# Two heads per 32-column tile in the mixing of a narrow attention, two back transposes for four, and a new order of steps

## The chip, the cores and the metric

The kernel runs on one core of a Trainium2 chip. The metric is the device time of one launch in microseconds. The five engines of the core work at once: TensorE (PE) multiplies and transposes and writes PSUM, VectorE (DVE) and ScalarE (ACT) read PSUM and compute, GpSimd (POOL) computes on SBUF alone, and SyncE (SP) issues the transfers. Each runs its instructions in the order in which the program gives them and waits on semaphores.

## The reference

Sixteen sequences of 128 tokens with 128 features pass through two decoder layers. A second input gives each sequence 120 context rows of 96 features. Six blocks follow one another, each behind a layer normalization and added to its input:

```python
x = x + attention_0(norm(x))      # 16 heads of 8, causal, linear position bias
x = x + cross_0(norm(x), ctx)     # 16 heads of 8 over the context, then a two-layer MLP
x = x + experts_0(norm(x))        # softmax router, best 2 of 16 experts + a shared one, three rescaled sums
x = x + attention_1(norm(x))      # 16 heads of 8, causal, probabilities scaled by a gate per key side token
x = x + cross_1(norm(x), ctx)     # 16 heads of 64 over the context
x = x + experts_1(norm(x))        # best 1 of 4 experts, then a layer normalization
```

In each attention, for head `h` with its slices of queries, keys and values:

```python
probs = softmax(q_h @ k_h.T * scale + bias_or_mask)
out[:, h] = probs @ v_h
```

The change concerns the product `probs @ v_h` of the three attentions with heads of 8 (the "narrow" ones, called a0, a1 and a2 in the code).

## The kernel before

**Samples and slots.** One sequence is a sample `n`, 0 to 15. It lives in slot `s = n % 4`; each slot has its own buffers and two PSUM banks of 512 fp32 columns, `b[s][0]` and `b[s][1]` (together `banks[s]`). So four samples are in work at a time, and a slot takes its next sample when it has finished the last. Four samples make a round, and there are four rounds.

**Steps.** Each engine has, for every sample, a dictionary of named steps in a fixed order: `x0.flip`, `a0.proj`, `a0.scores0` and so on for PE; `a0.exp0`, `a0.raw0` for ACT; `a0.shift0`, `a0.norm` for DVE; `x0.norm`, `e.step0` for POOL. Steps of different engines are tied by semaphores of the slot (`ev[...]`). How the four samples' steps are interleaved on an engine is told by a string of digits in the table `ORDER`: the function `walk` reads it digit by digit, and each digit names the slot whose next step is issued. PE's string has 1024 digits, ACT's 704, DVE's 720, POOL's 240. An engine never departs from it, so a step that waits holds back all that stand behind it.

**A narrow attention** treats its 16 heads in two halves of eight. For one half:

1. `scores` (L815, with bias L820 and mask L823): queries by keys, 128 rows by 8 x 128 (a1: 8 x 120) columns over both banks of the slot.
2. `shift` on DVE (L572, L573): row maxima, subtracted, into `big`.
3. `flip_scores` on PE (L832): eight transposes back to PSUM.
4. `exps` on ACT (L389): exp of all 1024 columns into `probs`, which is a part of `big`.
5. `mix` on PE (L841): eight products. The value columns of a head, eight of them and one column of ones for the sum, stand in a tile `v_ones` (`vv` in the code) of `VW = 32` columns per head, the other 23 being zeros. A product with 32 weight columns uses a quarter of TensorE's columns, and head `4i + j` of the half writes partitions 32j to 32j+31 of bank `i`. So four heads fill a bank's first 128 columns, and a half leaves its result in both banks.
6. `o_raw` on ACT (L394): copies both banks' 128 columns to `oraw`, a part of `extra`.

After the second half `o_back` (L848) transposes the four 128x128 pieces of `oraw` back to PSUM, `o_norm` on DVE (L581, L582) divides each head's eight columns by its sum, `o_flip` (L853) transposes the result, and the output projection follows (L867).

**Around it** stand the projections (L782 to L798), the experts (PE steps `e.h1a` to `e.outB`, L906, L923, L937, L945), the wide attention (steps `l.*`, L954 to L998) and the last expert block (`f.*`, L1008 to L1025, L875). Between the experts and the third narrow attention a sample passes `e.out`, three rescalings and the normalizations `x3.norm` and `x4.norm`, back and forth between DVE and POOL, before PE's step `x4.flip` can run. ACT computes exp (L389, L422, L374), silu (L426, L431) and gelu (L475) with tables that it loads when the family of functions changes.

## Time and profile before

| what | value |
|---|---|
| median of three runs | 1029.66 us (1027.06 to 1030.0) |
| the profiled execution | 1027.05 us |
| its span, first to last instruction | 1025.2 us |
| TensorE busy | 967.7 us, 94% of the span, 8688 matmul instructions |
| VectorE busy | 692.2 us, 68% |
| ScalarE busy | 413.8 us, 40% |
| GpSimd busy | 302.0 us, 29% |
| mean granted TensorE clock | 0.984 |

Busy time is the union of an engine's instructions. The ends of matmuls are modelled and overlap the next one's start, so the time from one start to the next is what an instruction takes in PE's queue. A matmul of fp32 data is two instructions in the trace, a transpose one. PEld is the load of a matmul's weights, which runs beside the matmuls.

### The profile page before, as it was taken

The numbers are of one execution on the slowest core, as the hardware profiler recorded it, in microseconds if no ns is written. First come the engines' busy times: TensorE is split into PE (matmuls) and PEld (weight loads), VectorE is DVE, ScalarE is ACT, GpSimd is POOL, SyncE is SP. The second block draws the span as 40 slices with busy tenths as digits, with TensorE's granted clock in tenths as the row PEclk, the third lists the DMA queues.
The fourth block names the chain that finished last, engine by engine and source line by source line (L and its number), as shares of the span: only waits on it lengthen the run. The fifth ranks groups of instructions, "written<-read, shape, count | busy, mean of one in ns | idle before, by whom it ended". The sixth has DMA issues, their size and how long they took to land.

```text
span 1025.2 us, 21129 instructions
## 1 busy us (share of the span) xinstructions
PE 967.7 (94%) x8688; PEld 782.5 (76%) x8688; DVE 692.2 (68%) x1992; ACT 413.8 (40%) x836; POOL 302.0 (29%) x580
## 2 busy tenths in 40 slices
PE   6999898999999999899999999899999989989997
PEld 3568884799766897589966699558995669946996
DVE  5886887664477688866367677776636766887642
ACT  2447304433345732443334561343333455143331
POOL 4112153103611226121541113611063112451125
PEclk9999999999999999999999999899999999999999
DMA  6300000000000000000000000000000000000000
GB/s 188 152 7 2 2 3 6 2 1 1 11 7 6 2 1 6 3 2 1 4 9 9 4 2 2 8 1 2 1 7 7 1 1 2 2 1 2 2 2 11
DMA packets 7712, 12.29 MB, mean 12 GB/s; under 512 B 2272, under 2 KB 6496, under 8 KB 7136
## 3 DMA queue, kind: packets, MB, share of 16 engines
q1 hardware_dynamic: 7616, 10.95, 3.3%
q8 instruction: 68, 1.11, 0.5%
q14 instruction: 28, 0.23, 0.1%
HBM read 9.89 MB, written 1.05 MB: 11 GB/s over the span
## 4 chain that ended last, share of the span: by engine, by line
PE 76%; DVE 10%; POOL 6%; ACT 5%; issue 2%; POOLq 0%; DVEq 0%; ACTq 0%
PE banks L832 10%; PE banks L815 8%; PE banks L945 6%; PE banks L906 5%; PE banks L990 4%; PE banks L841 4%; PE banks L875 4%; PE banks L980 3%; PE banks L954 3%; PE banks L1023 3%; PE banks L823 3%; PE banks L968 3%; DVE big L573 3%; DVE top L572 3%; PE banks L937 3%
## 5 line engine op out<-in xcount | busy, mean ns | idle before, releaser
L572 DVE TENSOR_REDUCE top<-banks 128x8 f32<-128x960 f32 (+1 forms) x128 | 151.8, 1186 | 90.8 <-PE banks L823 40.4
L311 POOL TENSOR_TENSOR rstd<-mean_var,powers 128x1 f32<-128x1 f32 x128 | 24.6, 192 | 510.7 <-DVE mean_var L547 510.6
L389 ACT ACTIVATE big<-banks 120x1024 f32<-120x1024 f32 (+1 forms) x128 | 130.2, 1022 | 107.4 <-PE banks L832 106.9
L573 DVE TENSOR_TENSOR big<-banks,top 128x960 f32<-128x960 f32 (+1 forms) x128 | 152.5, 1191 | 4.4
L832 PE MATMUL banks<-const,big 128*120 128x128 f32 (+1 forms) x1024 | 135.8, 277 | 3.9 <-DVE big L573 3.3
L832 PEld LDWEIGHTS banks<-const,big 128*120 128x120 f32 (+1 forms) x1024 | 114.6, 141 | 17.6 <-DVE big L573 9.9
L815 PE MATMUL banks<-extra,q_heads 32*128 32x512 f32 (+1 forms) x384 | 105.6, 642 | 5.5 <-ACT v_ones L383 2.3
L312 POOL TENSOR_TENSOR rstd<-rstd,powers 128x1 f32<-128x1 f32 x128 | 73.1, 571 | 10.0
L906 PEld LDWEIGHTS banks<-xT,weights 128*128 128x128 f32 x512 | 68.5, 195 | 2.2
L906 PE MATMUL banks<-xT,weights 128*128 128x128 f32 x512 | 68.5, 278 | 0.0
L841 PE MATMUL banks<-big,v_ones 128*32 128x128 f32 (+1 forms) x1536 | 60.8, 278 | 8.2 <-ACT big L389 8.0
L945 PE MATMUL banks<-weights,big 128*128 128x128 f32 x512 | 66.1, 287 | 0.0
L1023 PE MATMUL banks<-big,weights 128*128 128x128 f32 x512 | 65.8, 282 | 0.0
L945 PEld LDWEIGHTS banks<-weights,big 128*128 128x128 f32 x512 | 63.2, 201 | 0.1
L1023 PEld LDWEIGHTS banks<-big,weights 128*128 128x128 f32 x512 | 62.2, 192 | 0.7
L990 PE MATMUL banks<-lv,big 120*128 120x65 f32 x512 | 61.3, 274 | 0.0
L875 PE MATMUL banks<-weights,big 128*128 128x128 f32 x448 | 59.6, 279 | 1.8 <-ACT big L475 0.9
L394 ACT ACTIVATE extra<-banks 128x256 f32<-128x256 f32 x96 | 36.5, 382 | 59.9 <-PE banks L841 59.5
L990 PEld LDWEIGHTS banks<-lv,big 120*128 120x128 f32 x512 | 59.4, 192 | 0.8
L369 ACT ACTIVATE xT<-banks 128x128 f32<-128x128 f32 x80 | 22.0, 276 | 94.0 <-PE banks L776 93.6
L841 PEld LDWEIGHTS banks<-big,v_ones 128*32 128x32 f32 (+1 forms) x1536 | 36.4, 109 | 29.7 <-ACT big L389 17.1
L875 PEld LDWEIGHTS banks<-weights,big 128*128 128x128 f32 x448 | 53.9, 192 | 4.3 <-ACT big L475 3.0
(189 smaller groups left out, 1823.1 us busy)
## 6 DMA issues: line engine op xcount, KB each, us to landing
weights<-weights_dram SPq DMA_DIRECT2D x1, 2048.0 KB, 16.5
weights<-weights_dram SPq DMA_DIRECT2D x1, 1801.0 KB, 10.7
weights<-weights_dram SPq DMA_DIRECT2D x1, 1410.0 KB, 19.6
x_in<-x_dram SPq DMA_DIRECT2D x16, 64.0 KB, 1.9
out_dram<-xl SPq DMA_DIRECT2D x16, 64.0 KB, 1.5
raw_rows<-rows_dram SPq DMA_DIRECT2D x3, 256.2 KB, 5.7
ctx_in<-ctx_dram SPq DMA_DIRECT2D x16, 45.5 KB
const<-c_dram SPq DMA_DIRECT2D x1, 512.0 KB, 11.5
```

Of the source, the lines that this page charges most:

```text
L312: link(pool.tensor_tensor(rstd[s][:, 0:1], rstd[s][:, 1:2], minus_half, ALU.pow))
L389: act.activation(probs[s][0:keys, :], banks[s][0:keys, :], ACT.Exp, scale=scale)\
L572: link(dve.tensor_reduce(largest, sc, AX.X, ALU.max))
L573: dve.tensor_tensor(shifted[s][:, 0:8 * keys].rearrange("p (i j t) -> p i j t", i=2, j=4), sc, largest.unsqueeze(3).to_broadcast([128, 2, ...
L815: last = pe.matmul(b[s][i][:, 0:4 * keys], qq[s][rows_, :], kx[s][rows_, 0:4 * keys], start=True, stop=(a == 1))
L832: last = pe.transpose(b[s][i][0:keys, T * j:T * j + T], shifted[s][:, at:at + keys], ident)
L841: last = pe.matmul(b[s][i][VW * j:VW * j + VW, 0:T], vv[s][0:keys, VW * h:VW * h + VW], probs[s][0:keys, T * (4 * i + j):T * (4 * i + j) + ...
L875: pe.matmul(b[s][1][:, 384:512], src[s][:, 128 * c:128 * c + 128], weight[:, 128 * c:128 * c + 128], start=(c == 0), stop=False)
L906: last = pe.matmul(b[s][j][:, 128 * c:128 * c + 128], w(2, name)[:, at:at + 128], xT[s][:, :], start=False, stop=(c == 3))
L945: pe.matmul(to, kept[s][:, 1024 * j + 128 * c:1024 * j + 128 * c + 128], w(2, "w2")[:, 128 * c:128 * c + 128], start=(c == 0), stop=False)
L990: last = pe.matmul(b[s][e][:, (LHD + 1) * c:(LHD + 1) * c + LHD + 1], probs[s][0:C, 512 * e + T * c:512 * e + T * c + T], lv[s][0:C, (LHD ...
L1023: pe.matmul(to, w(5, "w1")[:, FI * e + 128 * c:FI * e + 128 * c + 128], fT[s][:, T * e:T * e + T], start=(e == 0), stop=False)
```

## The change

`mix` puts two heads into one 32-column tile. Head `2j` and head `2j + 1` of a half both write partitions 32j to 32j+31 of the first bank. For the odd head the weights are read from 16 columns before its tile of `v_ones`, so that 16 columns of zeros come first and its values and ones land in the tile's upper half. The even head's product starts the sum, the odd head's is added. A half now leaves its result in 128 columns of one bank. `o_raw` copies 128 columns instead of 256, `o_back` makes two transposes for the four before, and `o_norm` reads 16 heads at a distance of 16 columns.

```diff
 def o_raw(a, half):
     act.wait_ge(ev[f"mixed{a}"][s], nth(n, f"mixed{a}", half))
-    act.activation(oraw[s][:, 256 * half:256 * half + 256].rearrange("p (i t) -> p i t", i=2),
-                   banks[s][:, :].rearrange("p (i t) -> p i t", i=2)[:, :, 0:T], ACT.Copy)\
+    act.activation(oraw[s][:, T * half:T * half + T], b[s][0][:, 0:T], ACT.Copy)\
         .then_inc(ev[f"oraw{a}"][s], 1)
...
 def o_norm(a):
-    o4 = b[s][0].rearrange("p (h d) -> p h d", d=VW)
+    o4 = b[s][0][:, 0:2 * T].rearrange("p (h d) -> p h d", d=VW // 2)
...
 def mix(a, keys, half):
     pe.wait_ge(ev[f"probs{a}"][s], nth(n, f"probs{a}", half))
-    for i in range(2):
+    for r in range(2):
         for j in range(4):
-            h = 8 * half + 4 * i + j
-            last = pe.matmul(b[s][i][VW * j:VW * j + VW, 0:T], vv[s][0:keys, VW * h:VW * h + VW],
-                             probs[s][0:keys, T * (4 * i + j):T * (4 * i + j) + T], start=True, stop=True)
+            h = 8 * half + 2 * j + r
+            last = pe.matmul(b[s][0][VW * j:VW * j + VW, 0:T],
+                             vv[s][0:keys, VW * h - VW // 2 * r:VW * h - VW // 2 * r + VW],
+                             probs[s][0:keys, T * (2 * j + r):T * (2 * j + r) + T], start=(r == 0), stop=(r == 1))
     last.then_inc(ev[f"mixed{a}"][s], 1)
...
 def o_back(a):
     pe.wait_ge(ev[f"oraw{a}"][s], nth(n, f"oraw{a}", 1))
-    for i in range(4):
+    for i in range(2):
         last = pe.transpose(b[s][0][:, 128 * i:128 * i + 128], oraw[s][:, T * i:T * i + T], ident)
```

The table `ORDER` is written anew for all four engines. The steps and their number stay, and so do the waits of each. The first line of POOL's string, of 108 digits, shows the kind of it:

```diff
-        "021301230123001000021112302321321213323301230011232000312112233301230123000101021102301232132123233301230011"
...
+        "012301230123000010010112112221232323333301230012100023111322233301230120300000101111212122322332333301230012"
```

Behind line 394 the changed kernel's lines have numbers one lower, up to the mixing; from L848 on they are the same again. Three places of the order follow. The digit behind a buffer's name is its slot.

**First place, PE in round one, the end of the experts.** `v_ones` products are the mixing, `L961` is the value projection of the wide attention, `L945`/`L947` an expert output, `L815` scores, and `L776` with `xn` a flip of normalized input. Before:

```order
L947 MATMUL banks3<-row_parts,masksT3 128x128
L954 MATMUL banks2<-ctx_in2,weights4 128x120 x8
L961 MATMUL banks0<-weights4,ctx_in0 120x512 x2
L961 MATMUL banks2<-weights4,ctx_in2 120x512 x2
L961 MATMUL banks1<-weights4,ctx_in1 120x512 x2
L954 MATMUL banks3<-ctx_in3,weights4 128x120 x8
L776 MATMUL banks0<-const32,xn0 128x128
L782 MATMUL banks0<-xT0,weights3 128x128
L783 MATMUL banks0<-xT0,weights3 128x128
L788 MATMUL banks0<-weights3,xT0 128x130
L789 MATMUL banks0<-row_parts,const16 128x130
L961 MATMUL banks3<-weights4,ctx_in3 120x512 x2
```

The changed kernel (its L814 and L822 are scores and mask, its L775 the flip, its L831 the transposes of scores):

```order
L814 MATMUL banks0<-extra0,q_heads0 128x512 x2
L822 MATMUL banks0<-const16 128x512 x2
L945 MATMUL banks3<-weights2,big3 128x128 x8
L947 MATMUL banks3<-row_parts,masksT3 128x128
L775 MATMUL banks1<-const32,xn1 128x128
L945 MATMUL banks3<-weights2,big3 128x128 x8
L947 MATMUL banks3<-row_parts,masksT3 128x128
L831 MATMUL banks0<-const32,big0 128x128 x8
L781 MATMUL banks1<-xT1,weights3 128x128
L782 MATMUL banks1<-xT1,weights3 128x128
L787 MATMUL banks1<-weights3,xT1 128x130
L788 MATMUL banks1<-row_parts,const16 128x130
```

Before, the expert output of slot 3 (the first row) is the last of all, and what follows is the wide projections and the first flips. In the changed kernel the scores of slot 0's third attention stand ahead of both expert outputs of slot 3, and its score transposes ahead of the projections of slots 2 and 3. From the last expert output of slot 3 to that slot's own flip there are 27 rows in either program.

**Second place, ACT at the end of round one.** L475 (now L474) is the gelu of the last expert block, L389 the exp, L369 a copy of a flip, L470/L471 (now L469/L470) copies for the experts, L376 and L383 query and value copies. Before:

```order
L475 ACTIVATE big3<-banks3 128x512
L369 ACTIVATE xT1<-banks1 128x128
L369 ACTIVATE xT2<-banks2 128x128
L376 ACTIVATE q_heads1<-banks1 128x128
L383 ACTIVATE v_ones1<-banks1 128x16x8
L389 ACT_TABLE_LOAD
L389 ACTIVATE big0<-banks0 128x1024
L376 ACTIVATE q_heads2<-banks2 128x128
L383 ACTIVATE v_ones2<-banks2 128x16x8
L394 ACTIVATE extra0<-banks0 128x256
L389 ACTIVATE big1<-banks1 128x1024
```

The changed kernel:

```order
L474 ACTIVATE big2<-banks2 128x512
L369 ACTIVATE xT1<-banks1 128x128
L389 ACT_TABLE_LOAD
L389 ACTIVATE big0<-banks0 128x1024
L376 ACTIVATE q_heads1<-banks1 128x128
...
L469 ACTIVATE big3<-banks3 128x512
L470 ACTIVATE masksT3<-banks3 128x128
L369 ACTIVATE xT2<-banks2 128x128
L474 ACT_TABLE_LOAD
L474 ACTIVATE big3<-banks3 128x512
L376 ACTIVATE q_heads2<-banks2 128x128
L383 ACTIVATE v_ones2<-banks2 128x16x8
L389 ACT_TABLE_LOAD
L389 ACTIVATE big1<-banks1 128x1024
```

Before, all four gelus of the round come first and one table load precedes the first exp of the next. In the changed kernel slot 0's exp of the next round stands ahead of slot 3's gelu, and each change of function has a load of its own. Over the whole program ACT has 36 table loads before and 48 now.

**Third place, PE, the first back transposes of the program.** L841 (now L840) is the mixing, L848 the back transposes, L832 (L831) transposes of scores, L853 the flip of the result. Before:

```order
L841 MATMUL banks0<-big0,v_ones0 32x128 x8
L841 MATMUL banks2<-big2,v_ones2 32x128 x8
L848 MATMUL banks0<-const32,extra0 128x128 x4
L832 MATMUL banks1<-const32,big1 128x128 x8
L853 MATMUL banks0<-const32,xn0 128x128
L815 MATMUL banks2<-extra2,q_heads2 128x512 x2
```

The changed kernel:

```order
L840 MATMUL banks3<-big3,v_ones3 32x128 x8
L840 MATMUL banks0<-big0,v_ones0 32x128 x8
L831 MATMUL banks1<-const32,big1 128x128 x8
L848 MATMUL banks0<-const32,extra0 128x128 x2
L814 MATMUL banks3<-extra3,q_heads3 128x512 x2
```

The group of back transposes has two in place of four, and one step of another sample, the transposes of scores of slot 1, stands between the mixing and it.

## Rows read from the trace of the kernel before

**Rows 1.** The page: span, busy times, the chain that ended last by engine.

```profile
span 1025.2 us, 21129 instructions
...
PE 967.7 (94%) x8688; PEld 782.5 (76%) x8688; DVE 692.2 (68%) x1992; ACT 413.8 (40%) x836; POOL 302.0 (29%) x580
...
PE 76%; DVE 10%; POOL 6%; ACT 5%; issue 2%; POOLq 0%; DVEq 0%; ACTq 0%
```

**Rows 2.** Busy time in stretches: start:end, length, per engine, granted clock, DMA share, GB/s.

```profile
0.00:25.00 25.00, 15.13 (x84) 9.25 (x84) 13.54 (x30) 5.15 (x15) 10.80 (x32) 1.00 0.60 180
125.00:150.00 25.00, 25.00 (x205) 23.43 (x204) 19.43 (x87) 3.41 (x9) 11.29 (x22) 0.93 0.01 2
150.00:175.00 25.00, 20.69 (x115) 11.94 (x113) 19.58 (x62) 10.98 (x23) 12.45 (x24) 0.93 0.03 8
400.00:425.00 25.00, 22.05 (x149) 13.16 (x149) 21.32 (x60) 11.91 (x24) 10.56 (x20) 1.00 0.03 7
650.00:675.00 25.00, 22.02 (x125) 11.95 (x124) 19.34 (x59) 11.21 (x21) 12.14 (x23) 0.86 0.03 8
900.00:925.00 25.00, 21.97 (x137) 11.58 (x135) 21.13 (x67) 11.86 (x25) 11.33 (x21) 1.00 0.00 1
1000.00:1025.20 25.20, 17.87 (x156) 16.73 (x154) 5.33 (x30) 4.07 (x11) 15.09 (x29) 0.91 0.04 11
```

**Rows 3.** Groups by line on PE: busy, mean ns, idle before, releaser.

```profile
L841 PE MATMUL banks<-big,v_ones 128*32 128x128 f32 (+1 forms) x1536 | 60.8, 278 | 8.2 <-ACT big L389 8.0
...
L848 PE MATMUL banks<-const,extra 128*128 128x128 f32 x192 | 30.3, 282 | 2.6 <-ACT extra L394 2.2
```

**Rows 4.** PE in order of time, 45.8 to 48 us: start, duration, operation.

```profile
45.82 0.64 PE L841 MATMUL banks<-big,v_ones 128*32 128x128 f32 x16
46.40 1.09 PE L832 MATMUL banks<-const,big 128*128 128x128 f32 x8
47.33 0.60 PE L848 MATMUL banks<-const,extra 128*128 128x128 f32 x4
47.76 0.38 PE L797 MATMUL banks<-ctx_in,weights 97*128 97x120 f32 x2
```

**Rows 5.** Groups by line on ACT: two copies out of PSUM.

```profile
L394 ACT ACTIVATE extra<-banks 128x256 f32<-128x256 f32 x96 | 36.5, 382 | 59.9 <-PE banks L841 59.5
...
L407 ACT ACTIVATE xT<-banks 128x128 f32<-128x128 f32 x48 | 13.1, 275 | 25.3 <-PE banks L853 25.2
```

**Rows 6.** What PE waited for: us in total, times, longest us.

```profile
PE banks L841 <- ACT big L389: 8.0, 15, 1.1
...
PE banks L848 <- ACT extra L394: 2.2, 6, 0.5
PE banks L815 <- ACT extra L394: 2.0, 5, 0.5
```

**Rows 7.** Groups on ACT: table loads.

```profile
L426 ACT ACT_TABLE_LOAD x14 | 18.0, 1283 | 0.2
...
L422 ACT ACT_TABLE_LOAD x9 | 11.5, 1283 | 0.2
...
L374 ACT ACT_TABLE_LOAD x4 | 5.1, 1283 | 0.1
...
L369 ACT ACT_TABLE_LOAD x1 | 1.3, 1283 | 0.7 <-PEq L1212 0.7
```

**Rows 8.** ACT in order of time around one table load.

```profile
83.48 0.28 ACT L369 ACTIVATE xT<-banks 128x128 f32<-128x128 f32 x1 [0.31 <-PE banks L776]
83.77 1.28 ACT L426 ACT_TABLE_LOAD   x1
85.07 0.37 ACT L426 ACTIVATE extra<-banks,weights 128x128 f32<-128x128 f32 x1
```

**Rows 9.** PE in order of time, 139.5 to 144 us.

```profile
139.29 0.70 PE L937 MATMUL banks<-const,big 128*128 128x2 f32 x5
...
140.13 3.61 PE L945 MATMUL banks<-weights,big 128*128 128x128 f32 x16
```

More of the change, by code:

```diff
@@ L95 @@
     "pool":
[L96 to L98 removed]
+        "012301230123000010010112112221232323333301230012100023111322233301230120300000101111212122322332333301230012"
+        "102003111322233301230120300001010111211222322323333301230012100023111322233301230120300001001111212122322323"
@@ L99 @@
+        "333301230012132310120233",
     "act":
[L100 to L103 removed]
@@ new lines @@
+        "01031330201321301232312130201230302130213201123211323233",
+    "dve":
+        "021031023123012031000211223120331320312031200311220003310012101221301202213330120200010003310311121311202221"
+        "320223123330323313020031301230110322210331002132021332112231000233011130221201233321302100301120122321032310"
+        "332100321100012230110010120132220133010320020001302312333111031201123122232223213330323313020031301230110232"
+        "210330012103221332112231002330011130122201233321032100301120221321032130332100321100122030010120110132212033"
+        "012020032103330012031113103211012322232223213330323313020031301230110232213301002130212332112231000233011103"
+        "221120233321032100310120221321032133023100321100102230011012010132202133012000230130032301211133120113021322"
+        "232223213330323313020031301231100232210330012103221332112231003321312233",
```

42 lines of the change are left out of this document (16 added, 26 removed).

## The prediction

> **What bounds the kernel now.** I read the page first [rows 1]. TensorE is busy for 967.7 of 1025.2 us, VectorE for 692.2, ScalarE for 413.8, and the chain that ended last runs on PE for 76% of the span. Tensor instructions are the bound, but not everywhere: a quarter of the chain passes through DVE, POOL, ACT and issue.
>
> Then I asked where PE is idle, by stretches of 25 us with the granted clock beside them [rows 2]. The stretch 0 to 25 us leaves 9.87 us idle (loads, first statistics) and the last 25.2 us leave 7.33 us (the closing normalizations on POOL). Between them the same place returns in each round of four samples: the four stretches that begin at 150, 400, 650 and 900 us, in which the samples leave the experts and enter the third attention, show PE at 20.69, 22.05, 22.02 and 21.97 of 25 us, so 4.31 + 2.95 + 2.98 + 3.03 = 13.3 us idle. VectorE is at 19.3 to 21.3 of 25 there. All the rest of the span holds the remaining 27 us of idle time, in small pieces. A microsecond of PE work removed is therefore worth nearly a microsecond, a little less where DVE sets the pace.
>
> **The back transposes.** Each of the 48 narrow attentions (16 samples, three attentions) now transposes four 128-column tiles back and will transpose two. That removes 2 x 48 = 96 PE instructions. The group's row says 30.3 us for 192, 158 ns each [rows 3], and 96 x 0.158 = 15.1 us is the ceiling. It overstates the edit: part of it is the fixed tail of each group, which two transposes have as well as four. The timeline gives the true step [rows 4]: four back transposes start at 47.33 and the next operation starts at 47.76, so 0.43 us for four, 0.108 each; the eight score transposes ahead of them run from 46.40 to 47.33, 0.116 each. So 96 x 0.108 = 10.4 us of PE's queue goes. The share of it that reaches the end lies between PE's share of the chain, 76% (7.9 us), and all of it. I take 0.85, halfway between 76% and PE's 94% of busy time: **-8.8 us**.
>
> **The mixing.** The number of matmuls stays at eight per half (each is two instructions in the trace, 1536 in all [rows 3]), with the same 32 weight columns and the same 128 moving columns. What changes is that the second four add into the tile that the first four wrote, instead of starting in the other bank, and that the weights of the odd head are read from 16 columns earlier, where the tile holds zeros. Each of today's matmuls already consists of two instructions that write one tile one behind the other, and 16 of them take 0.58 us from 45.82 to the next start at 46.40 [rows 4]. An addition onto a tile written four matmuls ago is milder than that, so I put it at nothing. The bound from above is that the second four wait out one whole matmul of the first, 278 ns by the group's mean [rows 3]: 96 halves x 0.278 = 26.7 us. That is a rival below.
>
> **The copy between them.** ScalarE copies 128 columns instead of 256. The row of now is 382 ns, and the nearest copy of 128x128 costs 275 ns [rows 5]: 0.107 us less for each of 96, 10.3 us of ACT. Most lies beside other PE work, since ACT is 40% busy. What PE visibly waits for this copy is 2.2 us at 6 places ahead of the back transposes and 2.0 us at 5 places ahead of the second scores [rows 6]. At 11 places x 0.107 that is **-1.2 us**; if it shortened nothing visible it would be 0, if all 4.2 us went it would be 4.2. The normalization on DVE reads the same 16 sums and 128 values as before, from half the columns: nothing.
>
> **The order, first part: function tables.** This is what speaks against the change. ScalarE loads a table each time its function family changes, 36 loads now, 1283 ns each [rows 7]: 14, 9 and 1 by three lines and 4 by each of three more, of which one is shown (14 + 9 + 1 + 12); in its timeline the load starts at 83.77 and the next activation at 85.07, so 1.30 us in ACT's queue [rows 8]. The order of ACT that the changed kernel builds has 48. Some of the 12 new ones are shown in the second place of the order above: the closing gelu of one sample and the first exp of the next round's samples now alternate. The exps stand directly ahead of PE's mixing, and that is the wait of PE on ACT that the trace shows most, 8.0 us at 15 places [rows 6]. 12 x 1.30 = 15.6 us is the ceiling, nothing is the floor (ACT idle for 60% of the span, and other samples' matmuls queued between transpose and mixing). Where a load stands ahead of an exp, PE has about one or two steps of other samples as cover, so I take a third: **+5 us**. The Trainium skill prices this otherwise: ScalarE: Activation LUTs, What ACT_TABLE_LOAD costs, gives a switch 1283 ns for the load and about 1380 ns more for a drain. The 1283 ns agree to the nanosecond; the drain does not show, since the copy ahead of the load ends at 83.76, 0.01 us before it, and the activation behind follows after 0.02 us [rows 8]. By the skill's 2.66 us the ceiling would be about 32 us and my third of it 11; I go by the row.
>
> **The order, second part: the sequence.** The new order staggers the samples. In the first round sample 0 begins its scores of the third attention before the two expert outputs of sample 3, where today all four samples' experts are through before any third attention starts; the next round's first flip also comes earlier. This fills PE's queue in just the stretches that hold 13.3 us of idle time. On the other side, the path from sample 3's last expert output to its own flip (x4.flip, which waits for three rescalings and two normalizations back and forth between DVE and POOL) still has 27 program rows of PE in front of it, as now, and DVE, which carries that path, must do shifts in between. So the wait at the last sample can stay. I take 5 of the 13.3 us, between nothing and all: **-5 us**. Whether new short waits appear elsewhere can't be read from the trace; the same size, 4 us, is my bound for a loss.
>
> At the start, PE now flips and projects sample 1 before sample 0's scores, which puts about 1.6 us (slow matmuls) ahead of DVE's first shift but takes them out from between the next two. I count nothing. At the end the last three steps on PE and POOL are those of sample 15, as now.
>
> **The sum.** 1027.05 (the profiled execution: span 1025.2 and 1.85 around it) - 8.8 - 1.2 + 5 - 5 = **1017.05, so 1017 us**. The three runs shown are 1027.06 to 1030.0 with their median 2.6 above the profiled one, so a median may land a microsecond or two above the sum; this lies within the range and I leave the number.
>
> **Rivals.**
> *The new order does more than I grant it.* All of the transposes count (10.4), the copy 1.2, the 13.3 us of idle time go, and the table loads cost 2: 1027.05 - 10.4 - 1.2 - 13.3 + 2 = 1004 us. For it: the idle time lies in one kind of place, and that is the place that is restaggered. Against it: DVE is at 77 to 85% there. Chance 0.17, its times 1003 to 1010.
> *The gain is given back.* The transposes are worth 7.9 us where DVE paces the attentions, no idle time is filled, and loads plus new short waits cost 8: about 1027 us. For it: every engine's queue is in strict program order, so one late exp holds all samples. Chance 0.13.
> *Slower, by table loads.* All 12 loads stand on the path: 1027.05 - 8.8 - 1.2 + 15.6 = 1032.65 us. It decides from about 10 us exposed, 0.8 us a load. For it: they stand ahead of exps and of the closing gelu, for which PE waits. Against it: ACT has the room. Chance 0.07. The skill's drain would be a further rival, 12 x 2.66 us exposed instead of 15.6, which would end at about 1049; the row contradicts it and I give it under 0.01.
> *Slower, by accumulation.* The mixing's second half stalls 0.278 us a time: 1027.05 - 10.0 + 26.7 = 1044 us. Against it stand the 16 instructions in 0.58 us. Chance 0.02.
> The forecast itself, 1011 to 1024, has 0.61.
>
> **The clock.** It can move any of these. In 125 to 150 us PE is never idle and yet the granted clock is 0.93, and sixteen matmuls (L945) take 3.61 us at the lower level, 1.2 GHz; what ran just before were matmuls that move two columns each [rows 9]. One such stretch costs (1 - 0.93) x 25 = 1.75 us [rows 2]. A new order can add or lose two: 3.5 us either way, contained in the range.
>
> **How the numbers follow.** The range takes in the filling rival's upper half and reaches to where the gain is given back: 1006 to 1028, leaving about 0.1 on each side. A measurement of this kernel can tell about 0.3%, 3.1 us, from no change, so faster means under 1026.6 and slower over 1032.8. Faster: 0.61 + 0.17 + 0.05 of the giving-back case = 0.83. Same: 0.07 of that case and 0.02 of the table case = 0.09. Slower: the rest, 0.08.
>
> **What would show it.** L848 with 96 instructions and some 20 us or less busy; PE's busy time lower by 10 to 15 us; the mixing group (now L840) at about 60 us for 1536; the copy at about 275 ns; 48 table loads and ACT about 5 us busier; less PE idle time around the entry to the third attention. I would be wrong if the mixing's busy time grew, if PE's waits for exp grew by over 8 us, or if PE idled longer ahead of the last sample's flip in each round than now.

## The result and the profile after

The changed kernel takes 999.56 us (median of four runs, 997.74 to 1001.14) beside 1028.36 us of the kernel before on the same chip (1026.46 to 1030.0). The ratio of the comparison is 0.9728, with an interval of 0.9698 to 0.9757 (the ratios of this document are those of whole comparisons, and not the quotients of the two medians, here 0.9720). In a later comparison it took 1000.43 us. Two executions of kernels further down, one of the old order only around the third attention and one of the twelve loads ahead of an exp, ran at a granted clock of 0.55 for 1612 and 1568 us, and no number here counts them. The forecast of 1017 us had the sign right and missed the size: the gain is 28.8 us, and the range ended at 1006.

The page of the changed kernel: span, busy times, chain by engine [rows 1].

```profile
span 997.8 us, 20944 instructions
...
PE 955.6 (96%) x8592; PEld 778.0 (78%) x8592; DVE 693.2 (69%) x1992; ACT 419.4 (42%) x848; POOL 299.7 (30%) x580
...
PE 82%; DVE 9%; POOL 4%; ACT 3%; issue 2%; POOLq 0%; DVEq 0%; ACTq 0%
```

The span is 27.4 us shorter. PE is busy for 12.1 us less (967.7 to 955.6) and idle for 15.3 us less (57.5 to 42.2). So at most 12.1 us are removed work. In truth it is less: the code of before with the new order, which removes no instruction, is already busy for 7.8 us less (959.9), because busy time also holds the ends of groups and the time at the lower clock. The chain runs on PE for 82% where it was 76%.

The stretches of 25 us (start:end, length, busy time by engine, granted clock) that answer to [rows 2]. The entry to the third attention of the last round now begins at 875 us.

```profile
0.00:25.00 25.00, 16.26 (x62) 9.04 (x64) 12.82 (x29) 5.13 (x14) 10.79 (x32) 1.00 0.64 208
125.00:150.00 25.00, 25.00 (x196) 22.44 (x195) 19.82 (x91) 7.14 (x14) 12.55 (x25) 0.93 0.02 5
150.00:175.00 25.00, 23.61 (x165) 16.17 (x165) 20.78 (x64) 8.77 (x19) 11.85 (x23) 0.93 0.02 4
400.00:425.00 25.00, 23.01 (x182) 13.92 (x182) 22.14 (x56) 9.45 (x20) 8.81 (x17) 1.00 0.02 4
650.00:675.00 25.00, 23.25 (x220) 15.31 (x219) 20.36 (x41) 11.46 (x23) 5.16 (x10) 1.00 0.02 5
875.00:900.00 25.00, 23.11 (x180) 15.23 (x179) 21.81 (x78) 8.79 (x21) 11.67 (x23) 1.00 0.01 1
```

The entry to the third attention still idles: 1.39 + 1.99 + 1.75 + 1.89 = 7.0 us where it was 13.3. That is 6.3 of the 15.3 us, and 1.1 went in the first stretch. Most of the other 7.9 lie in a second place that returns in the rounds two to four, the passage from the first attention to the context attention. Before:

```profile
275.00:350.00 75.00, 70.96 (x678) 48.96 (x677) 55.38 (x131) 41.33 (x89) 15.29 (x30) 1.00 0.02 6
525.00:600.00 75.00, 71.44 (x682) 49.42 (x681) 56.09 (x131) 40.06 (x85) 14.72 (x31) 1.00 0.02 6
775.00:850.00 75.00, 70.92 (x671) 48.61 (x670) 54.80 (x129) 37.44 (x83) 14.54 (x30) 1.00 0.01 2
```

The changed kernel:

```profile
275.00:350.00 75.00, 73.73 (x707) 53.85 (x706) 57.84 (x157) 47.39 (x100) 16.31 (x32) 1.00 0.02 6
525.00:600.00 75.00, 73.31 (x683) 55.94 (x682) 55.87 (x160) 40.50 (x92) 15.81 (x32) 0.98 0.02 6
775.00:850.00 75.00, 72.90 (x698) 58.72 (x695) 59.48 (x197) 42.01 (x93) 17.15 (x33) 1.00 0.01 2
```

PE idles there for 4.04 + 3.56 + 4.08 = 11.7 us before and 1.27 + 1.69 + 2.10 = 5.1 after, 6.6 us less.

The clock column says 1.00 for the first stretch, but PE starts at the slower level. Two instructions of L782 take 0.43 us to the next start at 14.76 us of the kernel before and 0.22 us at 17.18; in the changed kernel they still take 0.43 us at 20.11. So the mean clocks of this document count some 17 us (before) and 21 us (changed) as full speed that were not.

PE's groups, for [rows 3], and two more that the account needs:

```profile
L945 PE MATMUL banks<-weights,big 128*128 128x128 f32 x512 | 71.5, 301 | 0.0
L840 PE MATMUL banks<-big,v_ones 128*32 128x128 f32 (+1 forms) x1536 | 60.5, 280 | 4.1 <-ACT big L389 3.7
L937 PE MATMUL banks<-const,big 128*128 128x2 f32 x256 | 30.4, 249 | 0.0
L848 PE MATMUL banks<-const,extra 128*128 128x128 f32 x96 | 18.8, 283 | 1.2 <-ACT extra L394 1.2
```

The mixing has not changed (60.8 to 60.5 us). The back transposes lost 11.5 us of busy time. L945, which nobody edited, grew from 66.1 us to 71.5: more of it runs at 1.2 GHz, as the section on the clock shows.

What PE waited for (us in total, times, longest), the four largest rows and the one of the copy, for [rows 6]:

```profile
PE banks L775 <- POOL xn L313: 11.3, 7, 7.9
PE banks L923 <- DVE big L645: 3.7, 1, 3.7
PE banks L840 <- ACT big L389: 3.7, 10, 0.9
PE banks L1014 <- POOL big L328: 2.5, 4, 1.0
...
PE banks L848 <- ACT extra L394: 1.2, 3, 0.4
```

The wait of the mixing for the exp fell from 8.0 us at 15 places to 3.7 at 10. All waits of this view add up to 85 and 46.7 us before, 47 and 32.2 us after. The one of L923 is new. 7.9 us of each is the first flip of the program.

ACT's groups, for [rows 5] and [rows 7]:

```profile
L394 ACT ACTIVATE extra<-banks 128x128 f32<-128x128 f32 x96 | 26.1, 276 | 46.3 <-PE banks L840 45.2
L425 ACT ACT_TABLE_LOAD x13 | 16.7, 1283 | 0.2
...
L389 ACT ACT_TABLE_LOAD x9 | 11.5, 1283 | 0.2
L474 ACT ACT_TABLE_LOAD x7 | 9.0, 1283 | 0.1
```

### The profile page after: what moved, and what is told of

It reads as the page before. It is cut to its first block, busy times and chain, and to the rows that moved or that the text cites. A ratio compares the mean times of both kernels' runs of the same rounds, so it can differ in the third digit from the quotient of the medians.

```text
span 997.8 us, 20944 instructions
## 1 busy us (share of the span) xinstructions
PE 955.6 (96%) x8592; PEld 778.0 (78%) x8592; DVE 693.2 (69%) x1992; ACT 419.4 (42%) x848; POOL 299.7 (30%) x580
## 4 chain that ended last, share of the span: by engine, by line
PE 82%; DVE 9%; POOL 4%; ACT 3%; issue 2%; POOLq 0%; DVEq 0%; ACTq 0%
PE banks L831 10%; PE banks L814 9%; PE banks L945 6%; PE banks L906 6%; PE banks L840 5%; PE banks L1023 5%; PE banks L875 5%; PE banks L990 5%; PE banks L980 4%; PE banks L822 3%; PE banks L968 3%; PE banks L954 2%; PE banks L937 2%; PE banks L961 2%; DVE top L571 1%
## 5 line engine op out<-in xcount | busy, mean ns | idle before, releaser
L571 DVE TENSOR_REDUCE top<-banks 128x8 f32<-128x1024 f32 (+1 forms) x128 | 151.9, 1186 | 73.5 <-PE banks L980 30.9
L389 ACT ACTIVATE big<-banks 128x1024 f32<-128x1024 f32 (+1 forms) x128 | 130.1, 1023 | 114.0 <-PE banks L831 113.6
L572 DVE TENSOR_TENSOR big<-banks,top 128x1024 f32<-128x1024 f32 (+1 forms) x128 | 152.5, 1191 | 4.4
L831 PE MATMUL banks<-const,big 128*128 128x128 f32 (+1 forms) x1024 | 136.0, 277 | 2.3 <-DVE big L572 1.9
L831 PEld LDWEIGHTS banks<-const,big 128*128 128x128 f32 (+1 forms) x1024 | 115.1, 141 | 15.5 <-DVE big L572 7.2
L814 PE MATMUL banks<-extra,q_heads 32*128 32x512 f32 (+1 forms) x384 | 107.8, 652 | 2.5 <-ACT v_ones L383 1.6
L945 PE MATMUL banks<-weights,big 128*128 128x128 f32 x512 | 71.5, 301 | 0.0
L945 PEld LDWEIGHTS banks<-weights,big 128*128 128x128 f32 x512 | 69.0, 215 | 1.5 <-issue 0.8
L840 PE MATMUL banks<-big,v_ones 128*32 128x128 f32 (+1 forms) x1536 | 60.5, 280 | 4.1 <-ACT big L389 3.7
L369 ACT ACTIVATE xT<-banks 128x128 f32<-128x128 f32 x80 | 22.1, 276 | 95.3 <-PE banks L775 94.9
L875 PE MATMUL banks<-weights,big 128*128 128x128 f32 x448 | 60.3, 281 | 1.1 <-ACT big L474 0.9
L840 PEld LDWEIGHTS banks<-big,v_ones 128*32 128x32 f32 (+1 forms) x1536 | 36.8, 109 | 27.5 <-ACT big L389 17.2
L875 PEld LDWEIGHTS banks<-weights,big 128*128 128x128 f32 x448 | 53.9, 192 | 3.0 <-ACT big L474 1.6
L313 POOL TENSOR_SCALAR xn<-res,mean_var,rstd 128x128 f32<-128x128 f32 x64 | 51.3, 802 | 6.7
```

The lines of the kernel that those rows point to most:

```text
L389: act.activation(probs[s][0:keys, :], banks[s][0:keys, :], ACT.Exp, scale=scale)\
L571: link(dve.tensor_reduce(largest, sc, AX.X, ALU.max))
L572: dve.tensor_tensor(shifted[s][:, 0:8 * keys].rearrange("p (i j t) -> p i j t", i=2, j=4), sc, largest.unsqueeze(3).to_broadcast([128, 2, ...
L814: last = pe.matmul(b[s][i][:, 0:4 * keys], qq[s][rows_, :], kx[s][rows_, 0:4 * keys], start=True, stop=(a == 1))
L831: last = pe.transpose(b[s][i][0:keys, T * j:T * j + T], shifted[s][:, at:at + keys], ident)
L840: last = pe.matmul(b[s][0][VW * j:VW * j + VW, 0:T], vv[s][0:keys, VW * h - VW // 2 * r:VW * h - VW // 2 * r + VW], probs[s][0:keys, T * ( ...
```

## The experiments

Sixteen runs follow, one of them the changed kernel again. Edits are shown against the changed kernel unless said otherwise.

### Code and order apart

**The changed code with the order of before.** `ORDER` of before for all four engines, of which PE's first digits stand here.

```diff
-        "001102132302310203121023010301201310232102210321013232103230313011202320310302102312013213213203001312100322"
...
+        "002021310130012130123020102013013021010232131023121230322031231013020130212031031131020320121232132030232030"
```

> The new mixing, copy and back transposes, with the old order of steps on all engines. Theory A (the code is worth its removed work, the new order does the rest): 1018 us, that is 9 to 12 us under the kernel before, with PE's busy time about 12 us lower and its idle time within 3 us of the 57.5 us of before. Theory B (the shorter mixing-copy-transpose path is worth far more than its work, since every narrow attention passes it in series): 1008 us or less, with PE's idle time down by 10 us or more although no step has moved.

Measured: 1021.29 us (1019.79 to 1025.7) beside 1026.78 us of before, ratio 0.9946 [0.9924, 0.9968]. The code alone gives 5.5 us, where I had 10.0.

**The code of before with the new order.** The four edits of the code undone, the table kept.

```diff
-                    for r in range(2):
+                    for i in range(2):
...
-                    for i in range(2):
+                    for i in range(4):
                         last = pe.transpose(b[s][0][:, 128 * i:128 * i + 128], oraw[s][:, T * i:T * i + T], ident)
```

> The old mixing, copy of 256 columns and four back transposes, with the new order of steps on all engines. Theory A: 1011 us, PE idle about 43 us as in the changed kernel, PE busy as before (968). Theory B: 1019 us or more, PE idle 50 us or more. Theory C (the order fits the new code alone): 1027 us or more. If the two parts simply add, the gain here and that of the new code under the old order sum to 28 us.

Measured: 1003.42 us (1001.55 to 1003.81), ratio 0.9758 [0.9722, 0.9795]. The order alone gives 23.4 us, with its 12 additional table loads in it, where my two terms for it added up to nothing. This is the miss.

**Four back transposes in the changed kernel.** The two are made twice.

```diff
-                    for i in range(2):
-                        last = pe.transpose(b[s][0][:, 128 * i:128 * i + 128], oraw[s][:, T * i:T * i + T], ident)
+                    for i in (2, 3, 0, 1):
+                        last = pe.transpose(b[s][0][:, 128 * i:128 * i + 128], oraw[s][:, T * (i % 2):T * (i % 2) + T], ident)
```

> The changed kernel with two idle transposes more in each back step (the same two tiles transposed a second time into the second half of the bank, which nobody reads): the 96 PE instructions come back, the copy stays narrow, order new. By the start-to-start time of 0.108 us each and PE idle for only 4% now: 10 us more than the changed kernel, 1009 to 1010 us. If half of the transposes were hidden: 1005 us. If the saving was mostly the way from mixing to back step and not the queue: under 1003 us.

Measured: 1001.21 us (1000.85 to 1002.32), ratio 0.9746 [0.9711, 0.9782]. The 96 transposes are back, and the median is 1.6 us above the changed kernel's 999.56, or 0.8 above its 1000.43 in the later comparison. The changed kernel's own runs lie between 995.81 and 1002.28, so this says that the 96 cost little, and not exactly how much. The groups of this kernel:

```profile
L945 PE MATMUL banks<-weights,big 128*128 128x128 f32 x512 | 67.2, 289 | 0.0
...
L848 PE MATMUL banks<-const,extra 128*128 128x128 f32 x192 | 28.8, 277 | 1.2 <-ACT extra L394 1.2
```

L848 is 10.0 us longer than in the changed kernel and L945 4.3 us shorter. Adding up, from PE's whole timeline, the time from the start of each group to the start of the next less the idle time named there, L848 takes 23.3 us of the queue with four and 14.5 with two: 8.8 us, or 0.18 for each pair of transposes. Of these, L945 gives back 4.3 us and named waits 0.9. Another 2.3 are spread over many other groups. Short waits that the ends of the groups ahead of them cover would fit, but no view names them and no run isolates them.

**No addition in the mixing.** Odd heads write the second bank; their half of the attention's output is left out, and the value tiles carry more ones.

```diff
-                            last = pe.matmul(b[s][0][VW * j:VW * j + VW, 0:T],
+                            last = pe.matmul(b[s][r][VW * j:VW * j + VW, 0:T],
...
-                                             probs[s][0:keys, T * (2 * j + r):T * (2 * j + r) + T], start=(r == 0), stop=(r == 1))
+                                             probs[s][0:keys, T * (2 * j + r):T * (2 * j + r) + T], start=True, stop=True)
```

> The changed kernel, but the odd heads' products go into the second bank and start a sum of their own, so nothing is added onto the even heads' tile; the odd heads are left out of the output, and ones stand in more columns of the value tiles to keep the sums finite. Instructions and their sizes are the same. If adding onto a tile just written costs nothing: within 1.5 us of the changed kernel. If it stalls the array: faster, by up to 26 us.

Measured: 999.71 us (999.24 to 1000.8), ratio 0.9727 [0.9691, 0.9762], L840 again 60.5 us. Here an addition onto a tile written four products ago costs nothing that can be seen.

### Where the order's gain lies

The orders of before and of now can be joined where a set of finished steps is possible in both. In each of these kernels all engines follow the one order up to such a point and the other behind it.

**The new order only around the entry to the third attention.** The string of PE begins as before; in each round the new order's steps stand between the first `e.outA` and the last `a2.scores0`.

```diff
-        "001102132302310203121023010301201310232102210321013232103230313011202320310302102312013213213203001312100322"
...
+        "002021310130012130123020102013013021010232131023121230322031231013020130212031031131020320121232132030232030"
...
```

> The changed code, with the order of before everywhere except in one stretch of each round, from the first expert output (e.outA) to the last first scores of the third attention (a2.scores0), where the new order's steps stand. 36 table loads as before. All-old order took 1021.3, all-new 999.6, so 21.7 us are to be placed. Theory P (the prediction's: the order fills the idle time at the entry to the third attention): nearly all is gained here, 1000 to 1005. Theory Q (the gain is spread over the whole program, each step that a neighbour covers saves its idle time and the tail of the group ahead of it): the stretches hold 6.3 of the 15.3 us of idle time that went, so about 40% is gained, 1012.

Measured: 1029.65 us (1026.29 to 1030.85), ratio 1.001 [0.9994, 1.0026]: 8.4 us above the old order everywhere.

**The old order only there.** The first difference on PE:

```diff
-        "300131011202212012002330131130313022201230313012302023102001003131203013201312031012302312312032130212010231"
+        "300131011202212012033021330231132213332021300311021200303121013000020013201312031012302312312032130212010231"
```

> The mirror of the run ahead: the new order everywhere except from the first expert output to the last first scores of the third attention in each round, where the order of before stands. 48 table loads as in the changed kernel. Theory P: nearly all of the 21.7 us is lost again, 1016 to 1020. Theory Q: about 40% is lost, 1008. If the two orders only work as a whole, both this run and the one ahead end near 1021.

Measured: 1065.71 us (1057.67 to 1065.8), ratio 1.037 [1.0331, 1.0409]. Both theories failed for both runs. PE's longest row of waits there:

```profile
PE banks L779 <- POOL xn L317: 24.5, 11, 7.9
```

With the changed code it was 11.5 us in the whole old order and 11.3 in the whole new one. All named waits grew from 32.2 us to 70.0, and the granted clock fell from 0.981 to 0.961, which costs some 22 us more. That an old stretch expects its four samples level and gets them staggered, so that the flips wait for normalizations, is my reading of it; no run tests it alone.

**Two rounds of the one, two of the other.** Old up to the first flip of sample 8 and then new (the table begins as in the first of these), and the mirror.

> The changed code with the order of before for samples up to the first flip of sample 8 (two rounds) and the new order for the rest, one seam; 44 table loads. All-old took 1021.3, all-new 999.6. The mixed orders of four stretches ended at 1029.7 and 1065.7, so a seam costs. If the gain is spread evenly over the rounds: about 1010, plus a seam of 1 to 5. If it lies in the start and the first round: 1018 to 1021. If it lies in the end: 1000 to 1003.

> The mirror: the new order up to the first flip of sample 8, then the order of before; 40 table loads. If the gain is spread evenly: about 1010, plus a seam of 1 to 8 (this seam goes from staggered samples to an order that expects them level). If it lies in the start and the first round: 1000 to 1003. If it lies in the end: 1018 to 1021.

Measured: 1015.35 us (1012.84 to 1026.39), ratio 0.9903 [0.9869, 0.9938], and 1019.41 us (1015.82 to 1021.29), ratio 0.9917 [0.9885, 0.9949]. Against 1021.3 all old they gain 5.9 and 1.9 us, together 7.8 of 21.7. The rest is lost at the seams or needs the order as a whole; the runs don't tell which. How the gain is spread can't be read more finely in this way, and that stays open. The wide range of the first is the clock's: eight executions at 0.979 to 0.986 took 1012.84 to 1018.08 us, and two at 0.967 and 0.968 took 1026.39 and 1026.25.

### The table loads

**Twelve more, ahead of an exp.** In six samples a gelu of one column, whose result is not used.

```diff
                     act.wait_ge(ev[f"flipped{a}"][s], nth(n, f"flipped{a}", half))
+                    if a == 0 and half == 1 and n in (2, 5, 6, 9, 10, 14):
+                        act.activation(probe[:, 0:1], qq[s][:, 0:1], ACT.Gelu)
                     act.activation(probs[s][0:keys, :], banks[s][0:keys, :], ACT.Exp, scale=scale)\
```

> The changed kernel with a gelu of one column (its result unused) ahead of the second exp of the first attention in six samples, which makes 12 more table loads, 60. The prediction charged 5 us for the 12 loads that the new order adds, a third of 12 x 1.30 = 15.6. If loads are hidden by ScalarE's idle time: 1000 (within 1). By the prediction's third: 1004 to 1005. If each stands on the path: 1015. These stand directly ahead of an exp, two together, so they are the worst placed ones: a value under 1005 means that the prediction's charge was too high.

Measured: 1021.76 us (1016.59 to 1027.71), ratio 0.995 [0.9917, 0.9983]: 22.2 us above the changed kernel, clock 0.963 to 0.974.

**Twelve more, behind it.** The same two lines, behind the exp.

> The changed kernel with the same one-column gelu in the same six samples as in the run with twelve more loads (1022.8), but behind that exp instead of ahead of it: 60 table loads again. If a load's price is its time on ScalarE: about 1022 again, or 1015. If what counts is whether PE waits for the activation behind the load (theory of place): 1000 to 1006, and the waits of the mixing for the exp stay near 3.7 us instead of 15.6.

Measured: 1018.53 us (1011.71 to 1019.1), ratio 0.9891 [0.9848, 0.9935], 18.1 us above the changed kernel in the same comparison. The theory of place fails as I had put it: behind the exp they are hardly better. The row of the mixing's wait in the one kernel and in the other:

```profile
PE banks L843 <- ACT big L392: 15.6, 14, 3.3
```

```profile
PE banks L843 <- ACT big L390: 7.9, 13, 2.2
```

It was 3.7 us. Named waits explain 13.0 us (11.9 of them the mixing's) and 5.7; much of the rest is TensorE's clock, 0.974 and 0.966 in the profiled executions where the changed kernel has 0.981. In the second of the two it falls within 1 us behind this wait of the mixing for the exp:

```profile
48.88 0.65 PE L843 MATMUL banks<-big,v_ones 128*32 128x128 f32 x16 [2.22 <-ACT big L390]
```

The stretch of 20 us behind it, with the granted clock as third from the end:

```profile
50.00:70.00 20.00, 19.41 (x82) 12.36 (x84) 15.59 (x33) 4.73 (x16) 4.66 (x9) 0.50 0.04 11
```

So 12 loads for which the order holds no room cost 1.5 to 1.9 us each, above the 1.30 that I had called the ceiling. That no cost is seen of the 12 of the change is then no property of loads; I take it that the order holds room for them, but no run has the new order without them. ACT in order of time, where the exp of one sample follows the gelu of another (the second place of the order shown ahead):

```profile
263.15 0.60 ACT L474 ACTIVATE big<-banks 128x512 f32<-128x512 f32 x1 [4.93 <-PE banks L1025]
263.64 0.27 ACT L369 ACTIVATE xT<-banks 128x128 f32<-128x128 f32 x1
263.94 1.28 ACT L389 ACT_TABLE_LOAD   x1
265.23 1.02 ACT L389 ACTIVATE big<-banks 128x1024 f32<-128x1024 f32 x1
```

and PE meanwhile:

```profile
265.93 0.60 PE L1014 MATMUL banks<-const,big 128*128 128x128 f32 x4
266.37 0.22 PE L1015 MATMUL banks<-const,masks 128*128 128x128 bf16 x1
266.52 0.64 PE L840 MATMUL banks<-big,v_ones 128*32 128x128 f32 x16
```

The mixing starts without idle time, 0.27 us behind the exp's end at 266.25. Of the ten waits of the mixing for an exp, none lies within 6 us behind one of the nine loads of L389.

### TensorE's clock and the transposes

**Ninety-six transposes elsewhere.**

```diff
                     pe.wait_ge(ev["kept"][s], nth(n, "kept", 1))
+                    for _ in range(6):
+                        pe.transpose(b[s][0][:, 384:512], sh[s][:, 128:256], k32("ident"))
                     pe.matmul(b[s][0][:, 128:256], sh[s][:, 128:256], w(2, "s2"), start=True, stop=False)
```

> The changed kernel with 96 transposes of 128x128 more, six in each sample's norms step ahead of the two-column matmuls of L937 (their result is overwritten at once). They take as much of PE's queue as the 96 that the change removed, but stand where PE waits for nothing. Putting the 96 back at their own place cost only 1.6 us. Theory C (the removed transposes had kept the clock up: with two instead of four the two-column matmuls are followed by more time at 1.2 GHz, which gives back some 4 us): here too the clock rises to about 0.986, L945 falls from 71.5 to about 67, and the time is 1003 to 1006. Theory H (the four back transposes were mostly hidden behind waits for copies and DVE, and the clock is chance): full price, 1009 to 1011, clock 0.980 to 0.982.

Measured: 1002.29 us (998.87 to 1007.29), ratio 0.9741 [0.9707, 0.9775], clock 0.983 to 0.993: nearer to theory C, but the four runs lie too far apart to tell. In the profiled execution (1007.29 us) five of the sixteen trains of two-column products are still followed by a fall of the clock, with six transposes directly ahead of each train.

**The two-column products taken apart.** One product of the first expert output behind each; nothing added.

```diff
                     for c in range(8):
                         pe.matmul(b[s][0][:, 2 * c:2 * c + 2], squares[s][:, 128 * c:128 * c + 128], k32("pair"),
                                   start=True, stop=True)
+                        pe.matmul(b[s][1][:, 0:D], kept[s][:, 128 * c:128 * c + 128],
+                                  w(2, "w2")[:, 128 * c:128 * c + 128], start=(c == 0), stop=False)
...
-                    for c in range(8):
+                    for c in range(8 if j == 1 else 0):
```

> The changed kernel with the same instructions, but the eight two-column products of each sample's norms step (L937) stand one by one between the eight products of the first expert output (L945), which followed them. TensorE's granted clock fell to 1.2 GHz behind about seven of the sixteen norms steps of the changed kernel. Theory C (the clock takes back part of what the removed transposes gave, and it falls for these runs of two-column products): the clock rises from 0.981 to 0.988 or more, L945 falls from 71.5 us to about 64, and the time is 992 to 996. Theory N (the fall is not tied to them): 0.981 and 1000, or 1001 to 1003 because VectorE gets the norms some 1.7 us later.

> The run ahead, with the 96 back transposes put back. With the products not interleaved the 96 cost 1.6 us in the medians, and by my count 6.6 at an equal clock. Theory C: where the clock stays up in both, they cost their time in TensorE's queue less a little, 6 to 10 us above the run ahead. Theory H (they are mostly hidden): again within 3 us of it.

Measured: 1004.19 us (1002.88 to 1006.43), ratio 0.9771 [0.9734, 0.9808], and with four back transposes 1008.1 us (1007.07 to 1008.5), ratio 0.9804 [0.9768, 0.984]. The clock went to 0.989 in both profiled executions, as theory C says. The time rose all the same: PE idles 50.1 us instead of 42.2, in my reading because the norms come later. At the same clock the 96 transposes are worth 3.9 us, below the 6 to 10 that theory C gave: between these two L848 takes 8.8 us more of the queue and the span grows by 4.8. Named waits give back 0.4 of the other 4.0 us; the rest is spread over many groups.

**Only two products moved up.** Behind the third and the sixth.

```diff
                     for c in range(8):
                         pe.matmul(b[s][0][:, 2 * c:2 * c + 2], squares[s][:, 128 * c:128 * c + 128], k32("pair"),
                                   start=True, stop=True)
+                        if c in (2, 5):
+                            pe.matmul(b[s][1][:, 0:D], kept[s][:, 128 * (c // 3):128 * (c // 3) + 128],
+                                      w(2, "w2")[:, 128 * (c // 3):128 * (c // 3) + 128], start=(c == 2), stop=False)
...
-                    for c in range(8):
+                    for c in range(0 if j == 1 else 2, 8):
```

> The changed kernel with only two of the first expert output's products moved up, behind the third and the sixth of the eight two-column products of the norms step, so that VectorE gets the norms 0.46 us later and not 1.8. With all eight interleaved the clock rose to 0.989 and the time to 1004.2, PE's idle time to 50 us. If three two-column products in a row keep the clock as eight single ones did, and 0.46 us of lateness costs little: clock 0.988, 993 to 997, faster than the changed kernel. If the clock needs the whole interleaving: 0.981 and 1000 to 1001.

> The changed kernel once more, unedited, beside the three runs of this call. All theories: 999.6 within 1.5, clock 0.980 to 0.984. A clock that varies from run to run as much as between kernels (0.986 in some) would weaken what I say of the clock.

Measured: 995.01 us (990.78 to 997.65), ratio 0.968 [0.9649, 0.9711], clock 0.984 to 0.990; the changed kernel beside it 1000.43 us (995.81 to 1002.28), ratio 0.9726 [0.9695, 0.9756], clock 0.979 to 0.982. Same work, 5.4 us less, faster than both kernels; the slowest of the six runs overlaps the fastest of the changed kernel's. PE idles as long as in the changed kernel (42.0 and 42.2 us). By the mean clocks of the profiled executions, 24 of 992 us are at 1.2 GHz where it was 38 of 998, and half of the difference, some 7 us, is time won: that covers the whole difference of the spans, 6.1 us. In PE's timeline of the changed kernel, the eight products of two instructions stand in one train:

```profile
135.16 1.90 PE L937 MATMUL banks<-const,big 128*128 128x2 f32 x16
136.92 0.36 PE L939 MATMUL banks<-const,extra 128*128 128x2 f32 x2
137.15 3.43 PE L945 MATMUL banks<-weights,big 128*128 128x128 f32 x16
```

and here the same place with the train in three pieces (L940 and L948 are the first expert output):

```profile
135.59 0.78 PE L937 MATMUL banks<-const,big 128*128 128x2 f32 x6
136.24 0.47 PE L940 MATMUL banks<-weights,big 128*128 128x128 f32 x2
136.54 0.73 PE L937 MATMUL banks<-const,big 128*128 128x2 f32 x6
...
138.02 1.58 PE L948 MATMUL banks<-weights,big 128*128 128x128 f32 x12
139.44 0.22 PE L950 MATMUL banks<-row_parts,masksT 128*128 128x128 bf16 x1
139.50 2.00 PE L948 MATMUL banks<-weights,big 128*128 128x128 f32 x16
```

Sixteen instructions take 3.43 us above and 2.00 below. The stretch 125 to 150 us of this kernel shows the granted clock at 1.00 where the changed one has 0.93:

```profile
125.00:150.00 25.00, 25.00 (x206) 21.94 (x206) 20.69 (x98) 7.14 (x14) 13.40 (x26) 1.00 0.02 5
```

**Six back transposes.** Each of the two made three times.

```diff
-                    for i in range(2):
+                    for i in (1, 0, 1, 0, 0, 1):
```

> The changed kernel with six back transposes instead of two (each of the two made three times), 192 more in all. The first 96 more took 8.8 us of PE's queue and cost 1.6 us, because L945 was 4.3 us shorter at a higher clock and short waits shrank by about 3. The next 96 find less of both: if these give-backs are used up, 1008 to 1011 in all; if more PE work always buys clock and cover, 1003 to 1005; if the first price was luck in the clock, anything between, with the clock telling it.

Measured: 1011.97 us (1011.52 to 1013.55), ratio 0.9852 [0.9822, 0.9883], clock 0.984 to 0.986: 11.5 us above two, 10.8 above four. The first 96 cost 0.8 to 1.6 us and the next 96 all of their time (L848 takes 10.0 us more of the queue than with four): the give-backs are used up.

## Why the prediction was wrong, point by point

**The order's second part: -5 us, the failing step.** With the first part, +5, it made nothing; measured are -23.4 us. I read the idle time from four stretches, 13.3 us, and took 5. In those stretches the step was right: 6.3 us went. I called the other 27 us "small pieces" and gave them no chance to go, though 11.7 of them returned round by round in three stretches (6.6 went there), and I allowed nothing for what a wait hides. Between the kernel before and the old code with the new order, the waits that the timeline names fall by 14.3 us (those of the mixing for the exp by 4.5, those of L782 by 4.7, those of L901 by 2.9, against a new one of 3.7 ahead of L923), and the time from start to start without them by 8.9 us. Of the 8.9, some 2.7 are less time at 1.2 GHz (by the granted clocks over the span 31.9 us stood at it before and 26.5 here, and half of the difference is lost time). The remaining 6 I put down to the tails of groups: [rows 4] show 0.6 us for four transposes whose successor starts after 0.43, so 0.17 us of each wait counts as busy, and 38 fewer waits at 0.17 make 6.5. That last sum fits, but no run isolated it. So what the order gave is measured, 23.4 us, and 14.3 of it are named waits; which of its many moves gave them stays open.

**The order's first part: table loads, +5 us.** The charge belonged to places, and I gave it by number. The 12 loads are there (48, ACT busy 5.6 us more), but only five of them stand ahead of the exp of a narrow attention (L389 has 9 loads and had 4), and none of the nine has a wait of the mixing close behind it. Twelve others cost 18 and 22 us. No cost of the twelve is seen in this order, which was my floor, and the ceiling was too low for another. The rival made of it could not have come out as slower either: it ended at 1032.65 us, below my own limit of 1032.8, and its "about 10 us exposed" only cancels the gain.

**The transposes: -8.8 us.** In PE's queue L848 went down by 9.1 us in the old order (26.2 to 17.1) and by 8.9 in the new (23.5 to 14.5): the size was right. The share that reaches the end, 0.85, was not. With the copy, 5.5 us of 10.0 arrive in the old order, where named waits grew by 4.1 us (exp 1.3, shift 1.5, flips and normalization 1.4, experts 0.5, scores 0.2; the copy's fell by 1.0). In the new one 3.9 us arrive (less than the spread of the changed kernel's runs), and there L945 takes 4.1 back through the clock. This miss had the other sign: the code gave 4.5 us less than forecast, and so hid a part of what the order gave more.

**The copy: -1.2 us.** 382 to 276 ns as forecast. PE's waits for it fell from 4.2 us at 11 places to 2.4 at 6 in the old order. The short copy with four transposes stands 2.2 us below the old code in the new order. Right within its bounds.

**The mixing: nothing.** Right, by the run without addition.

**The clock: 3.5 us either way.** Against the old code in the new order it took about 4, inside the transposes' term. The trace had shown the place [rows 9], and I had treated it as chance. The changed kernel has 0.979 to 0.984 in all its ten runs, the one with four back transposes 0.986 in each run. In the changed kernel seven falls lie between 66 us and the tail; six begin within 2 us of the end of one of the sixteen two-column trains, the seventh behind a wait of 3.7 us. With the train in thirds two of the six remain, with it wholly interleaved none (one other fall there stands behind a wait of 1.5 us). With four back transposes only three of the sixteen trains have a fall behind them, in either code; why, no run shows. The Trainium skill (TensorE: Matmul & The Clock Gate, Part 1) says that the chip grants the clock by how busy TensorE has been. The busy column does not show it here: PE is busy for 25.00 of 25 us where the clock falls to 0.93.

**The rivals.** The nearest was "the new order does more", 1004 us, with all 13.3 us filled. It, too, looked only at the four stretches, so it is luck that its time lies near the measured one.

**The signs.** Of those that I named, every one came true: 96 instructions and 18.8 us of L848, PE busy for 12.1 us less, the mixing at 60.5 us, the copy at 276 ns, 48 loads, less idle time at the third attention. None of them looked at the order's gain elsewhere, so they could not tell 1017 from 1000 us.

## What to carry to other kernels

When an order of steps is derived anew, judge it over all waits of the bounding engine, and allow for the end of each group, which the busy column counts as work (0.17 us a wait would fit here); the worst stretches held only two fifths of the idle time that went. Work removed from the bounding engine's queue is worth less than its time, in part because waits and a lower clock take its place. Its worth is found by putting it back, and a second helping (1.6 us, then 10.8) shows how much slack there was. A train of tiny products is to be broken with real ones, as long as the result that someone waits for is not delayed: two moved products gave 5.4 us, eight lost about 4.

## What was unexpected of the hardware

- TensorE's granted clock falls while the engine is never idle, behind a train of 18 instructions that move two columns each (1.76 + 0.23 us). L945 then takes 3.43 us for 16 instructions and not 2.00. The clock falls behind six of sixteen such trains in one execution of the changed kernel and behind seven in another, not always the same ones.
- Time goes with the clock within one kernel: of eleven runs of the kernel before, the one at 0.990 took 1024.08 us and the one at 0.981 took 1031.4 us.
- A table load does not wait for the data of the activation behind it. All loads but the first start within 0.03 us of the end of ACT's preceding instruction, also where the activation then waited 1.6 to 3.5 us more for PE or DVE. No drain shows in any of the 48. By the drain of the Trainium skill (ScalarE: Activation LUTs, What ACT_TABLE_LOAD costs) each switch would take about 2.66 us; start to start it is 1.30 us.
